# A new order table for the five queues of a two-layer transformer kernel

## The chip, the cores and the metric

One core of one Trainium2 chip. The metric is the device time of one execution in microseconds (us). The profile's span, from the first to the last instruction, is a little shorter than that time.

## What is computed

Two layers with adaptive normalisation (adaLN) over x of shape (8, 512, 128), in float32. Layer 0 has attention with 16 heads of width 8 and rotary positions, and then a mixture of 8 experts of which each token takes 2. Layer 1 has a gated unit whose middle is a 256-wide softmax over channels, and then a feed-forward with GELU. Cut to what matters:

```
h = layernorm(x) * (1 + ca) + sa;  x = x + ga * L0_attn(h)       # qkv, rope, softmax(q k) v, w_out
h = layernorm(x) * (1 + cb) + sb;  x = x + gb * L0_ffn(h)        # top 2 of 8 experts, silu(w0) * w1, wo
h = layernorm(x) * (1 + ca) + sa;  x = x + ga * L1_attn(h)       # own layernorm, qk and hidden, sim = q^T k, softmax, W_out
h = layernorm(x) * (1 + cb) + sb;  x = x + gb * L1_ffn(h)        # 8 slices of tokens, one weight pair each: up, gelu, down
```

The shifts, scales and gates (sa, ca, ga, sb, cb, gb) are rows of silu(c) @ wmod, one set for each of the 8 batches and each layer; each |gate| is at least 0.25.

## The kernel before

The work is cut into 8 batches (b = 0 to 7) of 512 tokens, and each batch into steps of four stages:
- P: normalise x, turn it (xT), scale it (hT), project q and k (proj, three matmuls with high and low parts), rotate on VectorE (rot), split the result into bfloat16 parts (split) and store and reload them as the stacks qs and ks (store, stack). For batch 0 VectorE does steps that GpSimd does later (lo is hp_lo, L1575). Ahead of batch 0 come the weights and the modulation: tanh and silu of c, mod_columns (L921), mod_rows (L933) and on VectorE mod_second (L1557 to L1569), a chain of 18 instructions.
- A, attention: for each of 4 groups of heads, 8 steps max (two matmuls into scores_for_max, L991, then VectorE's TENSOR_REDUCE, L1628), the maxes split and turned into a row that a DMA puts beside the queries (mparts, mT, mrow), 8 steps exp (scores, L1015, then ScalarE's exponential, L1342), 4 steps pv, and pvT and onorm. After the last group oT turns the output and y multiplies it with the gated output weights (L1042).
- B, experts: x1, statistics, xT, gate, top, rank and place find each token's row; eight scatters by indirect DMA on GpSimd (L2043) and one load bring the rows, sorted by expert, as 15 tiles of 128 in four quarters; for each quarter rowT, two units w0 and w1 each (L1083), down (L1115) and a send; the experts' weights come in by a ring of two quarters (fetch). Eight gathers (L2052) and x2 bring the result back.
- C, layer 1: two normalisations, xT, qk, q_and_k on GpSimd (L675 to L680), hid, sim (L1174), softmax, out (L1198), then xT3, four rounds of up (L1225) with GELU, and dn (L1245).

For batch 7 many of C's and B's steps use other banks or other engines (VectorE does x2, the second modulation and q_and_k), since nothing else is left. PSUM has eight banks: two for max, two for exp, one for pv, one for units (expert_units), one for A's and B's small steps (shared_ab), one for P and C (shared_pc). Steps on one bank wait for the reader of the step before on that bank.

The order is written out. INSTANCES says how often each step runs in a batch; SLOTS gives for each engine (pe, act, dve, pool, sp) the place of every instance in that engine's queue. `order_of` sorts them and `walk` emits them:

```
for stage, step, args, b in order:
    do[stage, step](b, *args)
```

The engines run their queues in order and wait by semaphores, which count steps; SyncE's queue holds nearly all DMAs. Which step waits for which bank is worked out from the same order (`bank_waits`), so a new table changes those waits too. The table comes from a search that isn't in the program.

Of the kernel before, what the change touches and what calls it, by code (L numbers as in the profile page):

```python
# [79 lines left out]
        ("C", "out0"): dict(pe=(1, 2, 3, 18, 19, 20, 21, 1146)),  # L80
        ("C", "upb"): dict(pe=(4, 5, 6, 7, 8, 9, 10, 11, 12, 13, 14, 15, 16, 17, 1150, 1152)),
        ("C", "row"): dict(pe=(22, 23, 24, 25, 26, 27, 28, 1088)),
# [1 line left out]
        ("P", "colm"): dict(pe=(37, 38, 39, 40, 41, 42, 43, 44, 45, 46, 47, 48, 49, 50, 51, 52)),
# [2046 lines left out]
```

## Time and profile before

| | |
|---|---|
| runs | 1036.92, 1040.15, 1041.04 us; median 1040.15 |
| the profiled execution | 1039.45 us, its span 1037.6 us |
| mean granted TensorE clock | 0.888 |
| busy, share of the span | TensorE 811.4 us (78%), VectorE 705.1 (68%), ScalarE 578.7 (56%), GpSimd 488.4 (47%) |
| DMA | 116.44 MB, mean 112 GB/s |

PE is TensorE's matmuls, PEld its weight loads, DVE VectorE, ACT ScalarE, POOL GpSimd and SPq SyncE's queue. A busy share is a mean over a start, a middle and an end that differ; the stretches of time say more. In a timeline the bracket behind an instruction is the idle time of its engine just before it and what ended that. The clock is given as a share of 2.4 GHz; 0.5 is 1.2 GHz.

### The profile page before, as it was taken

The numbers are of one execution on the slowest core, as the hardware profiler recorded it, in microseconds if no ns is written. First come the engines' busy times: TensorE is split into PE (matmuls) and PEld (weight loads), VectorE is DVE, ScalarE is ACT, GpSimd is POOL, SyncE is SP. The second block draws the span as 40 slices with busy tenths as digits, with TensorE's granted clock in tenths as the row PEclk, the third lists the DMA queues.
The fourth block names the chain that finished last, engine by engine and source line by source line (L and its number), as shares of the span: only waits on it lengthen the run. The fifth ranks groups of instructions, "written<-read, shape, count | busy, mean of one in ns | idle before, by whom it ended". The sixth has DMA issues, their size and how long they took to land. (4 is left out here: it accounts for less than half of the span.)

```text
span 1037.6 us, 15670 instructions
## 1 busy us (share of the span) xinstructions
PE 811.4 (78%) x4984; PEld 460.5 (44%) x4984; DVE 705.1 (68%) x1394; ACT 578.7 (56%) x915; POOL 488.4 (47%) x623
## 2 busy tenths in 40 slices
PE   0445677697868979999899979998999885875576
PEld 0221123254424544555455346545645564763354
DVE  1656767666758897897898867859785563454663
ACT  1132666564557746785777746775686562452332
POOL 3142103402465557545855591577357648537201
PEclk9855998898989989999999989899999987886686
DMA  6164113616432626446444844161443147051001
GB/s 167 48 187 92 63 29 69 220 43 160 157 124 45 171 92 196 88 139 186 137 79 143 255 108 142 53 187 38 138 140 109 31 140 232 17 155 46 19 12 35
DMA packets 106748, 116.44 MB, mean 112 GB/s; under 512 B 16857, under 2 KB 85337, under 8 KB 105322
## 3 DMA queue, kind: packets, MB, share of 16 engines
q1 hardware_dynamic: 102010, 106.78, 37.1%
q0 software_dynamic: 4096, 8.40, 2.6%
q8 instruction: 41, 0.67, 0.3%
q14 instruction: 41, 0.34, 0.1%
q10 hardware_dynamic: 560, 0.26, 0.1%
HBM read 87.24 MB, written 27.77 MB: 111 GB/s over the span
## 5 line engine op out<-in xcount | busy, mean ns | idle before, releaser
L1628 DVE TENSOR_REDUCE negmax<-scores_for_max 128x2 f32<-128x1024 f32 x252 | 307.6, 1221 | 112.5 <-PE scores_for_max L991 109.3
L1342 ACT ACTIVATE probs<-scores 128x1024 f32<-128x1024 f32 x256 | 261.6, 1022 | 123.3 <-PE scores L1015 122.4
L1025 PE MATMUL weighted_values<-probs,vaug 128*32 128x512 f32 x1024 | 143.9, 635 | 1.9 <-ACT probs L1342 1.9
L1083 PE MATMUL expert_units<-xt,ring 128*128 128x128 f32 x840 | 125.3, 293 | 13.9 <-DVE mu L1785 9.4
L991 PE MATMUL scores_for_max<-ks,qs 48*128 48x512 bf16 x504 | 103.5, 407 | 40.8 <-DVE negmax L1628 37.8
L1083 PEld LDWEIGHTS expert_units<-xt,ring 128*128 128x128 f32 x840 | 108.0, 199 | 57.1 <-issue 51.4
L1015 PE MATMUL scores<-qs,ks 51*128 51x512 bf16 x512 | 103.0, 399 | 34.7 <-ACT probs L1342 25.3
L2043 POOL DMA_INDIRECT xs_d<-xbn,rowpos x64 | 64.0, 1000 | 45.1 <-DVE rowpos L1759 27.8
L2052 POOL DMA_INDIRECT y<-ys_d,rowpos x64 | 64.8, 1013 | 37.9 <-DMA ys_d<-slot_rows 21.2
L991 PEld LDWEIGHTS scores_for_max<-ks,qs 48*128 48x128 bf16 x504 | 24.6, 94 | 126.2 <-DVE negmax L1628 92.6
L1115 PE MATMUL shared_ab<-ring,mu 128*128 128x128 f32 x480 | 66.0, 294 | 1.7 <-ACT xt L1449 0.6
L1115 PEld LDWEIGHTS shared_ab<-ring,mu 128*128 128x128 f32 x480 | 61.2, 206 | 11.7 <-issue 10.9
L1015 PEld LDWEIGHTS scores<-qs,ks 51*128 51x128 bf16 x512 | 25.3, 94 | 78.2 <-ACT probs L1342 45.9
L1992 POOL CAST mpart<-negmax 128x16 bf16<-128x16 f32 x32 | 6.7, 210 | 97.9 <-DVE negmax L1628 97.9
L1385 ACT ACTIVATE th<-expert_units 128x512 f32<-128x512 f32 (+1 forms) x56 | 31.9, 570 | 32.9 <-PE expert_units L1083 32.7
L1778 DVE SCALAR_TENSOR_TENSOR mu<-th,expert_units 128x512 f32<-128x512 f32 (+1 forms) x56 | 36.1, 645 | 13.7 <-ACT th L1385 13.6
L1412 ACT ACTIVATE u<-shared_pc,bhh 128x512 f32<-128x512 f32 x28 | 19.2, 686 | 40.7 <-PE shared_pc L585 24.6
L1785 DVE TENSOR_TENSOR mu<-mu,expert_units 128x512 f32<-128x512 f32 (+1 forms) x56 | 36.2, 647 | 7.6 <-PE expert_units L1083 7.2
L1025 PEld LDWEIGHTS weighted_values<-probs,vaug 128*32 128x32 f32 x1024 | 20.5, 110 | 40.2 <-issue 36.3
L1873 DVE SCALAR_TENSOR_TENSOR u<-u,uz 128x512 f32<-128x512 f32 x28 | 22.1, 790 | 17.5 <-ACT u L1440 17.5
L1449 ACT ACTIVATE xt<-shared_ab,cols 128x512 f32<-128x512 f32 (+1 forms) x32 | 24.0, 749 | 17.7 <-PE shared_ab L1075 17.5
L1245 PE MATMUL shared_pc<-w,kq 128*128 128x128 f32 x224 | 30.8, 295 | 3.1 <-DVE qz L1799 1.4
(323 smaller groups left out, 1570.2 us busy)
## 6 DMA issues: line engine op xcount, KB each, us to landing
ring<-in_experts SPq DMA_DIRECT2D x120, 384.0 KB, 3.9
slot_rows<-xs_d SPq DMA_DIRECT2D x8, 960.0 KB, 5.7
ys_d<-slot_rows SPq DMA_DIRECT2D x24, 256.0 KB, 4.9
parts_d<-parts SPq DMA_DIRECT2D x15, 384.0 KB, 2.8
qs<-parts_d SPq DMA_DIRECT2D x14, 384.0 KB, 5.6
ks<-parts_d SPq DMA_DIRECT2D x14, 384.0 KB, 9.2
w<-in_L_ffn_w SPq DMA_DIRECT2D x16, 256.0 KB, 4.0
parts_d<-parts SPq DMA_DIRECT2D x15, 256.0 KB, 3.0
```

The source lines that it names most:

```text
L991: last = nc.tensor.matmul(max_bank(b, g, n)[:, 512 * m:512 * (m + 1)], qs[at, b % 2, p, t * P:(t + 1) * P], ks[at, b % 2, p, :], start=Tru ...
L1015: last = nc.tensor.matmul(se[:, 512 * m:512 * (m + 1)], ks[at, b % 2, p, kt * P:(kt + 1) * P], qs[at, b % 2, p, :], start=True, stop=True)
L1025: last = nc.tensor.matmul(pv[32 * j:32 * j + 32, :], vaug[:, kt, PAIRS * (j // 2) + GP * g + j % 2, :], probs[:, kt % 2, j % 2, j // 2, :] ...
L1083: last = nc.tensor.matmul(dst[:, at], ring[:, q % RING, j, first + f * P:first + (f + 1) * P], xt[:, q % 2, at], start=True, stop=True)
L1115: last = nc.tensor.matmul(m0[:, at], mu[:, (HALVES * q + f) % 4, at], ring[:, q % RING, j, 2 * HID + f * D:2 * HID + (f + 1) * D], start=( ...
L1342: nc.scalar.activation(probs[:, kt % 2, j, :, :].rearrange("p m s -> p (m s)"), se[:, :], ACT.Exp)\
L1385: nc.scalar.activation(th[:, u % 2, at], w0p(b, u)[:, at], ACT.Tanh, scale=0.5).then_inc(sig["b_tanh"], 1)
L1628: V.tensor_reduce(negmax[:, g % 2, :, n], max_bank(b, g, n)[:, :].rearrange("p (m s) -> p m s", m=2), AX, ALU.max, negate=True)\
L1778: V.scalar_tensor_tensor(out=mu[:, u % 4, at], in0=th[:, u % 2, at], scalar=1.0, in1=w0p(b, u)[:, at], op0=ALU.add, op1=ALU.mult).then_inc ...
L1785: V.tensor_tensor(mu[:, u % 4, at], mu[:, u % 4, at], w1p(b, u)[:, at], ALU.mult).then_inc(sig["b_mu"], 1)
L2043: G.indirect_dma_start(xs_d[:, :], bass.IndirectOffsetOnAxis(ap=rowpos[:, b % 2, c, t:t + 1], axis=0), xbn[:, t, :], None).then_inc(sig["b ...
L2052: G.indirect_dma_start(back[c][:, t, :], None, ys_d[:, :], bass.IndirectOffsetOnAxis(ap=rowpos[:, b % 2, c, t:t + 1], axis=0))\
```

## The change

Only the numbers of SLOTS change; no step, instruction form, size or buffer does. All five queues are touched. The table has one line less, so a line number of the changed kernel is one lower than here (L1042 becomes L1041). Two lines of the diff stand for the rest:

```
-        ("P", "colm"): dict(pe=(37, 38, 39, 40, 41, 42, 43, 44, 45, 46, 47, 48, 49, 50, 51, 52)),
-        ("P", "modpe"): dict(pe=(53, 54, 55, 56, 57, 58, 59, 60)),
-        ("P", "xT"): dict(pe=(61, 65, 69, 196, 309, 426, 567, 690)),
...
+        ("P", "colm"): dict(pe=(37, 39, 40, 41, 42, 43, 44, 45, 46, 47, 48, 49, 50, 51, 52, 53)),
+        ("P", "xT"): dict(pe=(38, 65, 73, 204, 311, 469, 581, 745)),
+        ("P", "modpe"): dict(pe=(54, 56, 57, 58, 59, 60, 61, 62)),
```

**The start, VectorE.** From silu's second pair to the first rotation (y is silu's input there, cols the modulation columns, mu the modulation rows). Before:

```order
L1547 COPY cols<-scores_for_max 128x8
L1548 TENSOR_SCALAR cols<-scores_for_max 128x8
L1655 TENSOR_SCALAR xp<-xp,mv_p,rstd_p 128x128 x4
L1557 COPY mu<-expert_units 8x384
L1557 COPY mu<-weighted_values 8x384
...
L1568 TENSOR_SCALAR th<-th 8x2x128
L1569 TENSOR_TENSOR mu<-th,y 8x2x128
L1575 TENSOR_TENSOR hp_lo<-xp,hp_hi 128x512
L1620 TENSOR_TENSOR rot<-shared_pc,cosT 128x512
```

and now:

```order
L1654 TENSOR_SCALAR xp<-xp,mv_p,rstd_p 128x128 x4
L1546 COPY cols<-scores_for_max 128x2x8
...
L1546 COPY cols<-scores_for_max 128x8
L1547 TENSOR_SCALAR cols<-scores_for_max 128x8
L1574 TENSOR_TENSOR hp_lo<-xp,hp_hi 128x512
L1556 COPY mu<-expert_units 8x384
L1556 COPY mu<-weighted_values 8x384
...
L1567 TENSOR_SCALAR th<-th 8x2x128
L1568 TENSOR_TENSOR mu<-th,y 8x2x128
L1619 TENSOR_TENSOR rot<-shared_pc,cosT 128x512
```

The normalisation of x and hp_lo have moved ahead of the chain on mu. On ScalarE wh_hi has moved ahead of the four steps on late constants, on SyncE the load of W_hidden from behind those constants to ahead of them, and on TensorE the first xT from behind mod_rows to between the two mod_columns. Further on, TensorE's xT of batch 2 goes from ahead of the first max to behind the fourth, and VectorE's first rotation of batch 2 from behind the third max to behind the seventh.

**Around the last y, TensorE.** y is L1042 on ga and pvs; gate is L1051. Before:

```order
L1042 MATMUL shared_ab<-ga,pvs 128x128 x4
L948 MATMUL shared_pc<-ident,xcn 128x128 x4
L1115 MATMUL shared_ab<-ring,mu 128x128 x8
L1225 MATMUL shared_pc<-xdn,w 128x512
L1083 MATMUL expert_units<-xt,ring 128x128 x4
L1146 MATMUL shared_pc<-wqk,xcn 128x256 x2
L1083 MATMUL expert_units<-xt,ring 128x128 x4
L1225 MATMUL shared_pc<-xdn,w 128x512
L1083 MATMUL expert_units<-xt,ring 128x128 x4
L948 MATMUL shared_ab<-ident,xbn 128x128 x4
L1051 MATMUL shared_ab<-gate_w,hb 128x8 x4
```

and now:

```order
L1041 MATMUL shared_ab<-ga,pvs 128x128 x4
L1082 MATMUL expert_units<-xt,ring 128x128 x4
...
L1173 MATMUL shared_pc<-kq 128x256 x8
L1082 MATMUL expert_units<-xt,ring 128x128 x3
L947 MATMUL shared_ab<-ident,xbn 128x128 x4
...
L1114 MATMUL shared_ab<-ring,mu 128x128 x8
L1082 MATMUL expert_units<-xt,ring 128x128 x3
L1197 MATMUL shared_pc<-wos,vg 128x128 x8
L1082 MATMUL expert_units<-xt,ring 128x128 x3
L1050 MATMUL shared_ab<-gate_w,hb 128x8 x4
```

At the last y, batch 5 now stands at its last hid and its sim (L1173), where before it stood at its xT and batch 4 was in its feed-forward. gate now stands behind batch 5's out (L1197). After rank follow xT3, the four up and the first dn of batch 5, and then the first rowT of batch 7; before, rowT stood behind the hid steps of batch 5. sim of batch 6 stands directly behind the last down of batch 7, where before qk, the two dn of batch 5 and the hid steps of batch 6 lay between.

**The last scatters and gathers, GpSimd.** The scatters of batch 7 (L2043), and after them the gathers of batch 6 (L2052). Before:

```order
L2043 DMA xs_d<-xbn,rowpos 1920x128 x7
L675 TENSOR_TENSOR kq<-qz,gam 128x512
L676 TENSOR_TENSOR kq<-qz,gam 128x512
L678 TENSOR_TENSOR kq<-kq,bet 128x512
L680 TENSOR_TENSOR kq<-kq,bet 128x512
L2043 DMA xs_d<-xbn,rowpos 1920x128
L2018 TENSOR_TENSOR w<-w,cgb 128x512
```

and now:

```order
L2028 TENSOR_TENSOR x<-x,b 128x512
L2042 DMA xs_d<-xbn,rowpos 1920x128 x8
L2051 DMA y<-ys_d,rowpos 128x128 x8
L631 TENSOR_TENSOR y<-y,pw 128x512
L632 TENSOR_TENSOR y<-y,pw 128x512
```

The four steps of q_and_k have gone from between the scatters. The gathers of batch 7 likewise: two of them stood ahead of the first q_and_k of batch 6, one between the two and five behind; now all eight stand behind both.

## Rows read from the trace of the kernel before

**Rows 1.** Busy time by stretch: us, PE, PEld, DVE, ACT, POOL, PEclk, DMA, GB/s

```profile
0.00:72.00 72.00, 21.43 (x68) 12.40 (x68) 31.73 (x86) 14.62 (x30) 22.54 (x23) 0.79 0.50 134
...
239.00:339.00 100.00, 76.09 (x488) 37.57 (x488) 69.02 (x129) 56.11 (x82) 47.68 (x67) 0.88 0.43 111
...
434.00:535.00 101.00, 96.71 (x661) 54.16 (x661) 85.99 (x163) 72.12 (x114) 59.52 (x80) 1.00 0.56 146
...
723.00:832.00 109.00, 97.18 (x642) 59.85 (x640) 73.50 (x172) 74.14 (x125) 61.54 (x81) 0.97 0.36 103
...
881.00:930.00 49.00, 41.11 (x248) 35.77 (x246) 24.59 (x63) 25.86 (x50) 23.80 (x28) 0.82 0.29 88
930.00:970.00 40.00, 21.81 (x82) 15.83 (x80) 18.48 (x38) 7.34 (x14) 21.85 (x20) 0.66 0.16 47
```
**Rows 2.** Timeline of the start: start us, us, engine line op [idle before]

```profile
23.63 0.69 DVE L1596 TENSOR_TENSOR wh_lo<-otok,wh_hi 128x512 fp32r<-128x512 f32 x1 [19.37 <-ACT wh_hi L1282]
...
27.45 0.16 DVE L1524 SCALAR_TENSOR_TENSOR y<-y 128x8 f32<-128x8 f32 x1
...
36.04 0.55 DVE L1557 COPY mu<-expert_units 8x384 f32<-8x384 f32 x1 [3.30 <-PE scores L933]
...
43.51 0.67 DVE L1575 TENSOR_TENSOR hp_lo<-xp,hp_hi 128x512 fp32r<-128x512 f32 x1
...
46.01 0.69 DVE L1620 TENSOR_TENSOR rot<-shared_pc,cosT 128x512 f32<-128x512 f32 x1 [1.83 <-PE shared_pc L585]
...
71.58 0.61 PE L991 MATMUL scores_for_max<-ks,qs 48*128 48x512 bf16 x2
...
90.68 0.64 PE L1015 MATMUL scores<-qs,ks 51*128 51x512 bf16 x2
```
**Rows 3.** Groups of instructions by line: the reductions of max on VectorE

```profile
L1628 DVE TENSOR_REDUCE negmax<-scores_for_max 128x2 f32<-128x1024 f32 x252 | 307.6, 1221 | 112.5 <-PE scores_for_max L991 109.3 <-POOL mpart L1998 2.3
```
**Rows 4.** Timeline of TensorE, 825 to 868 us: steps at the full clock

```profile
825.87 2.05 PE L1115 MATMUL shared_ab<-ring,mu 128*128 128x128 f32 x16
...
840.30 1.10 PE L1146 MATMUL shared_pc<-wqk,xcn 128*128 128x256 f32 x4 [0.56 <-ACT u L1440]
...
842.59 1.02 PE L1225 MATMUL shared_pc<-xdn,w 128*128 128x512 f32 x2
...
866.76 0.47 PE L583 MATMUL shared_pc<-n_hi,wh_lo 128*128 128x512 f32 x1 [0.87 <-DVE qz L1799]
...
867.30 0.40 PE L585 MATMUL shared_pc<-n_hi,wh_hi 128*128 128x512 f32 x1
```
**Rows 5.** Timeline from the last y to batch 7's normalisation, four engines' rows by time

```profile
832.49 1.13 PE L1042 MATMUL shared_ab<-ga,pvs 128*128 128x128 f32 x8 [1.59 <-ACT pvs L1297]
...
853.09 1.12 POOL L2043 DMA_INDIRECT xs_d<-xbn,rowpos  x1 [11.08 <-DVE rowpos L1759]
...
866.90 1.01 POOL L2043 DMA_INDIRECT xs_d<-xbn,rowpos  x1 [0.16 <-issue]
...
881.02 1.06 PE L1075 MATMUL shared_ab<-ident,slot_rows 128*128 128x128 f32 x4
...
914.57 3.75 PE L1083 MATMUL scores<-xt,ring 128*128 128x128 f32 x16 [4.78 <-issue]
...
930.01 0.37 SPq L845 DMA_DIRECT2D ys_d<-slot_rows  x1
...
932.24 1.10 POOL L2052 DMA_INDIRECT y<-ys_d,rowpos  x1 [1.81 <-DMA ys_d<-slot_rows]
...
953.93 0.94 POOL L2052 DMA_INDIRECT y<-ys_d,rowpos  x1 [0.30 <-issue]
...
955.14 6.21 PE L1174 MATMUL shared_pc<-kq 128*128 128x256 f32 x16 [1.45 <-ACT uz L1413]
...
963.82 1.04 POOL L1937 TENSOR_TENSOR rstd_c<-rstd_c,nhalf 128x4 f32<-128x4 f32 x1 [6.78 <-DVE rstd_c L1611]
...
971.20 1.08 DVE L1655 TENSOR_SCALAR xcn<-x,mv_c,rstd_c 128x128 f32<-128x128 f32 x4
```

More of the change, by code:

```diff
@@ L79 @@
 SLOTS = {
[L80 to L82 removed]
+        ("C", "out0"): dict(pe=(1, 2, 17, 18, 19, 20, 21, 1142)),
+        ("C", "upb"): dict(pe=(3, 4, 5, 6, 7, 8, 9, 10, 11, 12, 13, 14, 15, 16, 1150, 1152)),
+        ("C", "row"): dict(pe=(22, 23, 24, 25, 26, 27, 28, 1092)),
         ("P", "wT"): dict(pe=(29, 30, 31, 32, 33, 34, 35, 36)),
[L84 removed]
@@ new lines @@
+        ("B", "oT"): dict(pe=(176, 286, 407, 542, 678, 816, 958, 1077)),
+        ("B", "y"): dict(pe=(179, 299, 410, 546, 684, 837, 962, 1079)),
+        ("B", "xT"): dict(pe=(195, 312, 424, 568, 707, 851, 976, 1085)),
+        ("B", "gate"): dict(pe=(200, 317, 434, 572, 709, 856, 981, 1091)),
+        ("B", "rank"): dict(pe=(208, 326, 440, 577, 713, 861, 995, 1094)),
+        ("B", "rowT"): dict(pe=(245, 248, 270, 291, 378, 382, 399, 428, 512, 514, 536, 552, 644, 647, 668, 690, 781,
+        783, 800, 821, 906, 910, 926, 948, 1031, 1034, 1045, 1059, 1101, 1103, 1108, 1113)),
@@ new lines @@
+        694, 696, 698, 713, 714, 716, 718)),
+        ("C", "sim"): dict(pe=(474, 595, 728, 874, 983, 1083, 1133, 1148)),
+        ("C", "out"): dict(pe=(484, 605, 736, 882, 990, 1089, 1134, 1153)),
+        ("C", "xT3"): dict(pe=(496, 624, 753, 895, 1001, 1095, 1135, 1154)),
+        ("C", "up"): dict(pe=(499, 513, 523, 531, 629, 638, 646, 656, 757, 768, 778, 788, 898, 905, 913, 922, 1004,
+        1011, 1019, 1027, 1096, 1097, 1098, 1099, 1136, 1137, 1140, 1145, 1155, 1156, 1157, 1158), act=(277, 286, 293,
@@ new lines @@
+        ("P", "silu"): dict(act=(18, 19, 20, 21, 22, 23, 24, 25, 26, 27, 28, 29, 30, 31, 32, 33), dve=(74, 84, 85, 86,
+        87, 88, 89, 90, 91, 92, 93, 94, 95, 96, 97, 98)),
+        ("P", "hT"): dict(act=(34, 41, 46, 111, 170, 260, 332, 439)),
+        ("P", "split"): dict(act=(36, 39, 43, 47, 52, 65, 122, 128, 185, 198, 276, 296, 360, 385, 454, 468), dve=(131,
+        136, 138, 139, 146, 147, 148, 149, 150, 151, 152, 153, 154, 155, 156, 157), pool=(8, 9, 21, 25, 30, 33, 54,
+        57, 76, 80, 116, 129, 158, 170, 199, 207)),
@@ L293 @@
-        ("P", "stack"): dict(sp=(44, 48, 55, 71, 86, 106, 127, 149)),
-        ("B", "fetch"): dict(sp=(59, 60, 66, 67, 76, 77, 89, 92, 95, 99, 110, 112, 116, 122, 133, 134, 138, 142, 153,
-        154, 160, 162, 172, 176, 178, 181, 190, 192, 195, 199, 203, 204)),
-        ("B", "rows"): dict(sp=(61, 80, 100, 124, 146, 165, 184, 201)),
-        ("B", "send"): dict(sp=(69, 70, 74, 78, 90, 91, 96, 98, 111, 113, 117, 123, 136, 137, 139, 143, 155, 156, 161,
-        163, 174, 177, 179, 183, 191, 193, 196, 200, 205, 206, 207, 209)),
@@ new lines @@
+        ("B", "logits"): dict(dve=(255, 314, 377, 465, 549, 641, 722, 794)),
+        ("B", "top"): dict(dve=(256, 315, 378, 466, 550, 642, 724, 795)),
+        ("B", "place"): dict(dve=(260, 320, 381, 469, 553, 645, 733, 796)),
+        ("B", "weights"): dict(dve=(264, 350, 441, 517, 605, 681, 758, 805)),
+        ("C", "stats"): dict(dve=(353, 436, 520, 609, 685, 762, 807, 841)),
+        ("C", "stats2"): dict(dve=(361, 448, 527, 618, 693, 766, 813, 845)),
+        ("C", "qks"): dict(dve=(379, 384, 459, 467, 542, 547, 625, 632, 702, 706, 772, 774, 819, 823, 851, 854)),
@@ new lines @@
+        ("C", "rstd"): dict(pool=(93, 132, 172, 215, 247, 280, 309, 333)),
+        ("C", "rstd2"): dict(pool=(97, 137, 176, 219, 250, 283, 313, 334)),
+        ("C", "lo"): dict(pool=(101, 141, 181, 222, 254, 285, 315, 316)),
+        ("C", "rstd3"): dict(pool=(115, 155, 195, 235, 259, 289, 330, 336)),
+        ("P", "load"): dict(sp=(1, 26, 43, 56, 68, 88, 111, 137)),
+        ("P", "raw"): dict(sp=(2, 4, 5, 6, 7, 8, 9, 10)),
+        ("P", "late"): dict(sp=(3, 11, 12, 13, 14, 15, 16, 17)),
+        ("B", "blank"): dict(sp=(18, 19, 20, 21, 22, 23, 24, 25)),
@@ new lines @@
+        ("P", "stack"): dict(sp=(44, 48, 55, 67, 86, 109, 132, 155)),
+        ("B", "fetch"): dict(sp=(59, 61, 69, 72, 76, 78, 90, 93, 95, 99, 112, 115, 117, 121, 134, 139, 141, 144, 156,
+        161, 162, 165, 175, 178, 183, 185, 193, 196, 200, 201, 206, 209)),
+        ("B", "rows"): dict(sp=(63, 82, 101, 124, 147, 168, 187, 202)),
+        ("B", "send"): dict(sp=(70, 71, 77, 79, 91, 92, 96, 100, 113, 114, 118, 123, 136, 138, 143, 145, 158, 159,
+        164, 167, 176, 177, 182, 184, 194, 195, 198, 199, 207, 208, 210, 211)),
```

272 lines of the change are left out of this document (119 added, 153 removed), and 100 rows, old and new, of tables (SLOTS, act).

## The prediction

> **What bounds the kernel now.** I read the busy times by stretch first [rows 1], then the timeline of the start [rows 2], then the timeline from the last attention to the end [rows 5]. Three regimes show. In the first 72 us TensorE is busy for 21.43 us: one batch's set-up runs from engine to engine and nothing lies beside it. In the middle the kernel is full: from 434 to 535 us TensorE is busy for 96.71 of 101 us and VectorE for 85.99, and from 723 to 832 us still 97.18 of 109. From 832 us, when the last attention is done, it is a chain again: 21.81 of 40 us between 930 and 970. So an order can win in three ways: shorten the start, take work out of the last 205 us into the middle, or shorten the chain there. It can't win much in the middle, where TensorE has some 4 to 12% left.
>
> **The start.** Before, VectorE's first step after its memsets is wh_lo, and it waits 19.37 us for ScalarE's wh_hi, which stands behind the rescaling of the late constants [rows 2]. Split weights and silu stand behind it, so silu starts at 27.45. In the new order W_hidden is loaded fourteen transfers earlier and wh_hi is ScalarE's first step. But the tanh that silu needs still stands on ScalarE behind the late constants, and wh_hi, the last step ahead of it before, was done at 23.6. With a third of a us for the tanh and as much for the hand-over, silu starts at about 24.2: 3.3 us earlier, not 10.
> The larger edit is that hp_lo now stands ahead of the chain of 18 instructions on the modulation rows. Before, that chain starts at 36.04 and hp_lo follows at 43.51, the projection waits for it, and the rotation starts at 46.01. Now the projection can run beside the chain. The chain waits for TensorE's mod_rows and starts 3.3 us earlier, at 32.7; it takes 43.51 - 36.04 = 7.5 us, and the rotation starts at 40.2 instead of 46.01: 5.8 us earlier. What hides hp_lo and the projection (2.5 us) is those 7.5 us; without that cover they come back.
> Two more edits count before the first scores. TensorE's xT of batch 2 moves behind the fourth max; before, the first max stood behind it and started at 71.58. And the rotation of batch 2 moves from behind the third max to behind the seventh. The first scores for exp start at 90.68 before, after eight maxes, their split and a transfer. The rotation gives 5.8 us (lower end); a first max at about 60.5, as early as its stack can be there after that, would give 11 (upper end). I take 8.5, about half way, because the rotation (2.1 us on VectorE) still stands ahead of the eighth max. Once attention runs alone, a max comes every 1.7 us: 1221 ns of reduction and about 0.49 for the hand-over with TensorE, 109.3 us of such waits in all [rows 3]. The order doesn't change that, so the gain is carried on.
>
> **The middle.** Counted in the order, fourteen TensorE steps that came after the last attention's output product (L1042, step y) now stand ahead of it: one down, two units, the two dn, three hid, two qk, three up and one xT, and nothing went the other way. A unit is half a down's matmuls and a dn as many as a down; xT is four transposes, as rowT [rows 4, 5]: 2.05 + 2 x 1.03 + 2 x 2.05 + 3 x 0.94 (866.76 to 867.70) + 2 x 1.10 + 3 x 1.02 + 1.06 = 17.4 us. TensorE is busy for 89% of the time there at the end and for 96% at best [rows 1]; at 92% they take 19 us. The lower end is 10: part of them fills idle time. The upper end is 27: VectorE has 91 pairs of maxes back to back in the new order against 81, each with the 0.49 us that the hand-over costs [rows 3], and queues may stall behind new waits. TensorE's changes between tile shapes (48 or 51 rows, 128x32 and full) fall from 904 to 884. In the rows full matmuls follow each other across such a change with no gap of their own over 0.1 us, so this is worth 0 to 2 us, and I take 0. The Trainium skill says in "TensorEngine Tiling (Array Packing)", Key Properties, that a change of tiling mode drains the engine. The trace has the engine 96% busy through such changes, so by that rule the sum would stay within those same 2 us.
> So y starts at 832.49 - 8.5 + 19 = 843.
>
> **From the last y to the end.** Before this takes 1037.6 - 832.5 = 205.1 us. By pieces [rows 5]:
> (a) y to the first scatter, 20.6 us before. Now gate stands behind sim and out of batch 5. TensorE's own list from y to rank is y, four units ahead of sim and behind out and hid (5.8 us), sim (3.1 us, half of what 955.14 shows at the half clock, to 6.2; I take 3.7, as attention has only just ended and the clock is high there), in the wait for the softmax a down, xT and three units (5.7), then out 2, gate 1, two steps that open batch 7's banks 2, a down of three tiles 1.5 and rank: about 21.5. Rank to scatter is 2.4 us: 24, so 3.4 more.
> (b) First scatter to rowT, 27.9 us before. The eighth scatter came at 866.90, 13.8 us after the first, because q_and_k (four element-wise steps on GpSimd) stood ahead of it. Now all eight follow each other, each 0.94 and 0.30 of issue as the last gather shows, 8.7 in all: 5.1 us less. Before, TensorE also came to rowT late, from the hid steps, by up to 2.8 us. Now the whole feed-forward of batch 5 up to dn stands ahead of rowT, four rounds of up with two ScalarE and two VectorE steps at about 0.7 us each and their hand-overs, near 4 us a round (an estimate from the 0.7 us of such steps [rows 2]), and 4 for transposes and dn: 20 us, against 27.9 - 7.9 = 20 for scatters and row load. That ties; I take 20, 7.9 less.
> (c) rowT to the last send, 49.0 before. sim of batch 5 stood in it (6.2 us at the half clock, as batch 6's at 955.14) and its out (some 2 us, of which I count one): 7.2 less. Parts of batch 6 come in, in the wait for the third weight fetch, and I let them be hidden there (if not, 3 us).
> (d) Last send to the normalisation of batch 7 (L1655 at 971.20), 41.2 us before. The gathers began 2.2 us after the send and were spread by two q_and_k until 953.93; the normalisation then waited for batch 6's out, whose sim began at 955.14. Now the gathers are together, the last 2.2 + 7 x 1.24 = 10.9 us after the send; from there to the statistics' end it was 964.86 - 953.93 = 10.9 (963.82 and its 1.04). That makes 21.8. Batch 6 has its xT before the second down of batch 7 and its sim right behind the last down, and from sim to the normalisation it was 971.20 - 955.14 = 16.1 us: it is ready in time unless its hid steps are more than 5 us late. Two chains so close seldom meet well, so I add 3: 24.8, that is 16.4 less.
> (e) The rest, 66.4 us, is the same list with small swaps: 0.
> Sum: +3.4 - 7.9 - 7.2 - 16.4 = -28.1. The span is 843 + 205.1 - 28.1 = 1020.0 us, and with the 1.85 us around it (1039.45 - 1037.6) 1021.9: **1022 us**. The profiled execution of before is 0.7 us below the median of the runs, so that is 1.7% below the median.
>
> **Rivals.**
> 1. *Batch 7's own chain decides the tail.* None of the fourteen steps was on it. If (a) to (d) stay as long as they were, because gate now stands behind out of batch 5 and rowT behind its feed-forward, then y's later place is a plain loss: 1039.45 - 8.5 + 19 = 1050 us, slower. For it: the whole softmax of batch 5 with its two crossings to ScalarE now lies inside (a). Against it: before, the normalisation of batch 7 was ready and waited for batch 6. It decides from the point where the tail shrinks by less than 5.3 us.
> 2. *The half clock eats the tail's gain.* The granted clock is 0.82 from 881 to 930 and 0.66 from 930 to 970 [rows 1]. With fourteen steps fewer TensorE waits more, above all between rank and rowT. Sixteen matmul records of units take 3.75 us at 1.2 GHz (914.57), those of a down 2.05 at 2.4 GHz [rows 4, 5]. Batch 7's units are 120 such records: all at the lower level they cost 7.5 x 1.7 = 13 us, and the downs, half as many and partly slow already, some 1 more: 1022 + 14 = 1036, no change. The Trainium skill, "TensorE: Matmul & The Clock Gate", What's actually happening, calls the throttled clock the default that activity lifts; by that rule the thinner tail runs lower, and the trace agrees as far as its thinnest stretch, 930 to 970, has its lowest clock there.
> 3. *The gain at the start is absorbed.* If the middle can't carry it on, because its queues stall behind new waits, the 8.5 us are gone and the moved steps cost their upper 27: 1022 + 8.5 + 8 = 1038.5, no change again. For it: ten more pairs of maxes back to back. Against it: from 239 to 339 us TensorE is busy for only 76.09 of 100 us, so there is room [rows 1].
> 4. *The middle is better packed as well.* At the lower end of 10 us and 11 us at the start: 1022 - 9 - 2.5 = 1010.
>
> **How the numbers follow.** A measurement here can tell about 0.5% from no change, 5.2 us. Forecast 0.58 and rival 4 0.10 are faster: 0.68. Rival 2 with 0.10 and rival 3 with 0.06 make 0.16 for no change. Rival 1 has 0.16. The range goes from 1004 (rival 4 without the 3 us I added for the two chains, and 3 less in (a)) to 1045, which leaves out most of rival 1 and little else.
>
> **What would show it.** Rotation of batch 0 at 39 to 40 us, first max at 60 to 65, first exp scores near 80 to 82: the start. y (L1041 then) at 838 to 848 us: the middle. Eight scatters in under 10 us, rowT within 46 us of y, and the last gather less than 15 us after the last send: the tail. I am wrong if y comes after 851, if more than 200 us follow it, or if the clock after y is below 0.7 in most stretches.

## The result and the profile after

The changed kernel takes 999.59 us (median of 10 runs, 991.04 to 1008.22), the kernel before 1038.39 (median of 10 beside it, 1035.94 to 1042.16): 0.9614 of the time, 95% interval 0.958 to 0.9648. The ratio goes by the fast executions alone, eight of the ten here, since 1006.55 and 1008.22 us were slow ones; the two medians alone give 0.963. The kernel is faster by 38.8 us by the medians, where 17.5 were forecast against the profiled execution, and 999.59 lies below the range of 1004 to 1045. The profiled execution took 1002.27 us, its span is 1000.5 and its mean granted clock 0.906 (before 1037.6 and 0.888).

The start, in the timeline of the changed kernel (start us, us, engine, line; idle time before and what ended it):

```profile
28.21 0.69 DVE L1574 TENSOR_TENSOR hp_lo<-xp,hp_hi 128x512 fp32r<-128x512 f32 x1 [0.33 <-ACT hp_hi L1314]
32.41 0.55 DVE L1556 COPY mu<-expert_units 8x384 f32<-8x384 f32 x1 [3.51 <-PE scores L932]
39.57 0.67 DVE L1619 TENSOR_TENSOR rot<-shared_pc,cosT 128x512 f32<-128x512 f32 x1
...
60.07 0.61 PE L990 MATMUL scores_for_max<-ks,qs 48*128 48x512 bf16 x2 [0.52 <-DMA ks<-parts_d]
...
78.71 0.61 PE L1014 MATMUL scores<-qs,ks 51*128 51x512 bf16 x2
```

Against [rows 2] the chain on the modulation rows starts 3.6 us earlier, the rotation 6.4, TensorE's first max 11.5 and the first scores for exp 12.0.

The tail, in the timelines of TensorE, GpSimd and VectorE: the last y, the first and the last scatter, the first rowT of batch 7, a dn of batch 5 behind it, the first and the last gather, the normalisation of batch 7 and its sim:

```profile
830.08 1.13 PE L1041 MATMUL shared_ab<-ga,pvs 128*128 128x128 f32 x8
...
854.32 1.11 POOL L2042 DMA_INDIRECT xs_d<-xbn,rowpos  x1 [0.17 <-issue]
...
863.46 0.96 POOL L2042 DMA_INDIRECT xs_d<-xbn,rowpos  x1 [0.30 <-issue]
...
873.84 1.06 PE L1074 MATMUL shared_ab<-ident,slot_rows 128*128 128x128 f32 x4
884.11 3.75 PE L1244 MATMUL shared_pc<-w,kq 128*128 128x128 f32 x16 [9.22 <-DVE x L1897]
...
926.54 1.08 POOL L2051 DMA_INDIRECT y<-ys_d,rowpos  x1 [9.80 <-DMA ys_d<-slot_rows]
...
935.42 0.94 POOL L2051 DMA_INDIRECT y<-ys_d,rowpos  x1 [0.30 <-issue]
...
944.09 1.11 DVE L1654 TENSOR_SCALAR xcn<-x,mv_c,rstd_c 128x128 f32<-128x128 f32 x4 [1.13 <-POOL rstd_c L1936]
...
963.95 3.69 PE L1173 MATMUL shared_ab<-ring 128*128 128x256 f32 x16 [0.80 <-DVE ring L677]
```

The last y comes 2.4 us earlier than in [rows 5], although fourteen more steps of TensorE lie ahead of it, and 170.4 us follow it instead of 205.1. The eight scatters take 9.1 us where they took 13.8. Stretches by windows (TensorE, its weight loads, VectorE, ScalarE, GpSimd busy; granted clock, DMA share, GB/s): the middle of the kernel before, then the middle of the changed kernel and its tail in five pieces between the rows just shown:

```profile
100.00:832.50 732.50, 633.67 (x4196) 338.37 (x4192) 548.80 (x1037) 480.80 (x733) 371.81 (x503) 0.95 0.43 120
...
100.00:830.00 730.00, 638.82 (x4233) 342.37 (x4231) 545.37 (x1046) 489.48 (x749) 390.57 (x513) 0.96 0.44 123
...
830.00:854.30 24.30, 19.84 (x136) 16.70 (x137) 15.63 (x65) 10.81 (x24) 5.52 (x9) 1.00 0.09 28
854.30:873.80 19.50, 11.72 (x24) 5.46 (x25) 5.54 (x8) 7.67 (x13) 13.22 (x13) 0.50 0.83 266
873.80:926.50 52.70, 38.14 (x251) 34.37 (x250) 22.40 (x47) 20.57 (x36) 31.65 (x32) 0.86 0.30 89
926.50:944.10 17.60, 6.63 (x26) 5.00 (x24) 9.32 (x33) 3.44 (x9) 12.12 (x14) 0.59 0.21 56
944.10:1000.50 56.40, 38.57 (x152) 23.65 (x150) 34.52 (x83) 20.30 (x37) 4.06 (x4) 0.80 0.08 22
```

Over its whole middle TensorE was busy for 86.5% before and is for 87.5% now. Where the middle got its time shows in what the trace of before has and this one has not. These are all waits of TensorE over 3 us between 100 and 800 us in the kernel before, from its timeline:

```profile
196.90 0.61 PE L1015 MATMUL scores<-qs,ks 51*128 51x512 bf16 x2 [3.43 <-DMA qs<-mrow]
254.62 1.62 PE L1083 MATMUL expert_units<-xt,ring 128*128 128x128 f32 x6 [4.80 <-DVE mu L1785]
300.38 0.61 PE L1015 MATMUL scores<-qs,ks 51*128 51x512 bf16 x2 [6.21 <-ACT probs L1342]
381.30 0.61 PE L991 MATMUL scores_for_max<-ks,qs 48*128 48x512 bf16 x2 [3.69 <-DVE negmax L1628]
618.14 0.61 PE L1015 MATMUL scores<-qs,ks 51*128 51x512 bf16 x2 [5.05 <-DMA qs<-mrow]
```

That is 23.2 us. The changed kernel has no such wait over 3 us in that stretch. Behind the first, second, third and fifth stands a transfer, though only two name one. Ahead of 254.62 VectorE had stood for ga (L1687, the gated output weights of the next batch), ahead of 300.38 ScalarE for a store of parts, each with attention's steps queued behind it (timelines of VectorE and ScalarE, before):

```profile
250.97 0.29 DVE L1687 TENSOR_TENSOR ga<-wo0T,ga 128x128 f32<-128x128 f32 x1 [3.89 <-DMA ga<-mod_d]
...
298.78 0.63 ACT L1367 ACTIVATE parts<-rem 128x512 bf16<-128x512 f32 x1 [6.76 <-DMA parts_d<-parts]
```

### The profile page after: what moved, and what is told of

Read it like the earlier page. It is cut to its first block and busy times, and to the rows that moved or that the text cites. A ratio compares the mean times of both kernels' runs of the same rounds, so it can differ in the third digit from the quotient of the medians.

```text
span 1000.5 us, 15671 instructions
## 1 busy us (share of the span) xinstructions
PE 799.4 (80%) x4984; PEld 445.6 (45%) x4984; DVE 694.2 (69%) x1394; ACT 581.3 (58%) x915; POOL 489.0 (49%) x623
## 5 line engine op out<-in xcount | busy, mean ns | idle before, releaser
L990 PE MATMUL scores_for_max<-ks,qs 48*128 48x512 bf16 x504 | 104.4, 411 | 43.1 <-DVE negmax L1627 38.8
L1014 PE MATMUL scores<-qs,ks 51*128 51x512 bf16 x512 | 104.1, 403 | 17.6 <-ACT probs L1341 16.0
L2042 POOL DMA_INDIRECT xs_d<-xbn,rowpos x64 | 66.3, 1036 | 37.0 <-DVE rowpos L1758 19.1
L1114 PE MATMUL shared_ab<-ring,mu 128*128 128x128 f32 x480 | 61.1, 280 | 2.5 <-DVE mu L1784 0.9
L1114 PEld LDWEIGHTS shared_ab<-ring,mu 128*128 128x128 f32 x480 | 56.3, 191 | 14.1 <-issue 9.2
L1014 PEld LDWEIGHTS scores<-qs,ks 51*128 51x128 bf16 x512 | 25.4, 95 | 66.6 <-ACT probs L1341 41.9
L1224 PE MATMUL shared_pc<-xdn,w 128*128 128x512 f32 x56 | 39.1, 786 | 10.5 <-ACT u L1439 5.7
L1777 DVE SCALAR_TENSOR_TENSOR mu<-th,expert_units 128x512 f32<-128x512 f32 (+1 forms) x56 | 36.1, 645 | 13.3 <-ACT th L1384 13.1
L1244 PEld LDWEIGHTS shared_pc<-w,kq 128*128 128x128 f32 x224 | 29.4, 212 | 19.5 <-issue 12.6
```

What stands on the lines that cost most here:

```text
L990: last = nc.tensor.matmul(max_bank(b, g, n)[:, 512 * m:512 * (m + 1)], qs[at, b % 2, p, t * P:(t + 1) * P], ks[at, b % 2, p, :], start=Tru ...
L1014: last = nc.tensor.matmul(se[:, 512 * m:512 * (m + 1)], ks[at, b % 2, p, kt * P:(kt + 1) * P], qs[at, b % 2, p, :], start=True, stop=True)
L1114: last = nc.tensor.matmul(m0[:, at], mu[:, (HALVES * q + f) % 4, at], ring[:, q % RING, j, 2 * HID + f * D:2 * HID + (f + 1) * D], start=( ...
L1224: nc.tensor.matmul(m1[:, :], w1[:, at], nt3, start=True, stop=True).then_inc(sig["c_up"], 1)
L1244: last = nc.tensor.matmul(m1[:, at], gl[:, c, at], w2[:, c, :], start=(c == 0), stop=(c == FCH - 1))
L2042: G.indirect_dma_start(xs_d[:, :], bass.IndirectOffsetOnAxis(ap=rowpos[:, b % 2, c, t:t + 1], axis=0), xbn[:, t, :], None).then_inc(sig["b ...
```

## Experiments

The kernels are made of the two tables alone. "The order of before up to X, then the new one" means: on each queue first what that kernel had started by X, in its order, and then all that is left, in the other's. In the diffs a row is stage.step arguments@batch in the queue of the named engine. Line numbers differ by some from kernel to kernel. Each time stands beside runs of the kernel before on the same chip, and the ratio is to those. A difference to the changed kernel is one of medians (its own is 999.59 us) taken in different measurements; with the intervals of both ratios it is good to some 5 to 9 us.

**1 and 2: the start alone, and taken back.**

```diff
 start_new: all queues, up to the first A.exp@0
-order of before
+new order
 start_old: the same, from the changed kernel
-new order
+order of before
```

> The kernel before with the start of the new order: all five queues follow the new table up to the first scores for exp of batch 0, and the table of before for all that is left. In the profiles the first scores for exp come at 90.7 us before and at 78.7 with the new order. Theory A, the start is a term of its own and is carried to the end: first exp scores at 78 to 80, 1038.4 - 12 to - 8 = 1026 to 1030 us. Theory B, the middle of before absorbs it, since its stalls hang on transfers and on full queues: 1036 to 1040 us, the last y still near 832.

> The changed kernel with the start of before: the old table up to the first scores for exp of batch 0, the new one from there. Theory A, the start is worth 8 to 12 us wherever it stands: 999.6 + 8 to + 12 = 1008 to 1012 us. Theory B, absorbed: within 3 us of 999.6. If start_new shows nothing and this shows 8 to 12, the gain of the start needs the new middle behind it.

Measured: start_new 1029.27 us, 0.9889 (0.9835 to 0.9943); start_old 1015.94, 0.9776 (0.9723 to 0.9829). Theory A: the start alone brings 9.2 us, and taking it back costs 16.3, more than expected. Of the 12.0 us at the first scores for exp, start_new's profile has 9.0 left at the first oT (146.4 us against 155.4) and 7.2 at the last. In it the last oT (ScalarE's copy ahead of y) is at 824.6 against 831.8, and its stalls of 3.1 to 6.5 us at 248, 292, 373 and 613 are the old ones; so most of the lead of the start goes through the old middle.

**3 and 4: the tail's order, and the front's.**

```diff
 tail_new: all queues, behind the last B.y@7
-order of before
+new order (the fourteen steps then stand first)
 tail_old: from the changed kernel, behind B.y@7
-new order
+order of before (the fourteen steps are done)
```

> The kernel before up to its last y (with some 3 us more), then the new order for all that is left. The fourteen TensorE steps that the change took ahead of the last y lie behind it again. Theory A, the order of the tail is worth most of the 34.7 us that the tail lost, and the fourteen steps (17.4 us) find place in its waits or cost up to their length: 1038.4 - 34.7 = 1004 to 1021 us. Theory B, the tail is shorter because the fourteen steps are gone from it: 1035 us or more.

> The changed kernel up to its last y, then the order of before for what is left, without the fourteen steps, which are done. Theory A, the tail's own order counts: scatters and gathers spread again, sim of batch 6 late, qk of batch 7 behind its hid steps; 15 to 30 us slower than the changed kernel, 1015 to 1030 us. Theory B, the moved steps count: within 5 us of 999.6.

Measured: tail_new 1050.37 us, 1.0123 (1.0071 to 1.0175); tail_old 1023.62, 0.9862 (0.9809 to 0.9915). tail_new is in theory B's range and tail_old in theory A's, so neither theory holds alone. From last y to end, by the profiles: 205.1 us with old front and old tail, 194 with the new front alone (1020.4 - 826), 215 with the new tail alone (1048.1 - 833.5), 170.4 with both. The fourteen steps are worth 11 us where the tail keeps its order. The new tail's order costs 9.5 us if they aren't done, and brings 24 if they are: in tail_new the first scatter comes at 901.7, 68 us after y, behind steps that the new order takes as done. That they cause the whole loss was not isolated.

**5 and 6: qk of batch 7 ahead of its hid steps.** The new order from the normalisation of batch 7 on:

```diff
 TensorE, end_new (end_old: the reverse, from the changed kernel)
-C.up 0@6, C.xT@7, C.hid 0,2@7, C.up 1@6, C.hid 1,3@7, C.qk 0,1@7, C.up 2@6, ..., C.sim@7
+C.up 0,1@6, C.xT@7, C.qk 0@7, C.up 2@6, C.qk 1@7, ..., C.hid 0,2@7, C.up 3@6, C.hid 1,3@7, C.sim@7
```

> The kernel before up to the normalisation of batch 7 (L1655 at 971.20 in its profile), then the new order for what is left: the qk steps of batch 7 and their four element-wise steps stand ahead of its hid steps. Before, 66.4 us follow that normalisation, with the whole new order 56.4. Theory A, this swap is worth the ten: 66.4 falls to 56 to 59 us and the time to 1028 to 1031 us. Theory B, the ten come from TensorE's clock and from what else is left to do there: 1036 to 1040 us, and sim of batch 7 still some 27 us after the normalisation.

> The changed kernel up to the normalisation of batch 7 (944.09), then the order of before. Theory A: sim of batch 7 comes 27 us after that normalisation instead of 20, 7 to 10 us slower, 1007 to 1010 us. Theory B: within 3 us of 999.6.

Measured: end_old 1007.7 us, 0.9719 (0.9665 to 0.9773), 8.1 more than the changed kernel (10.9 by the ratios): theory A. In its profile 64.4 us follow the normalisation of batch 7, in the changed kernel 56.4; sim of batch 7 comes 26.9 us after the normalisation, in the changed kernel 19.9:

```profile
941.05 1.12 DVE L1664 TENSOR_SCALAR xcn<-x,mv_c,rstd_c 128x128 f32<-128x128 f32 x4 [1.13 <-POOL rstd_c L1946]
...
968.00 5.77 PE L1183 MATMUL shared_ab<-ring 128*128 128x256 f32 x16 [3.43 <-DVE ring L687]
```

end_new: 1036.88 us, 0.9978 (0.9946 to 1.0009): nothing for certain, as theory B had it, and sim of batch 7 comes 27.3 us after the normalisation, but not for theory B's reason. In end_new's timeline of VectorE, between the two normalisations of batch 7:

```profile
974.19 0.69 DVE L664 TENSOR_TENSOR hc<-hc,crow 128x512 f32<-128x512 f32 x1
982.22 0.69 DVE L1883 SCALAR_TENSOR_TENSOR u<-u,uz 128x512 f32<-128x512 f32 x1 [7.34 <-ACT u L1450]
982.83 0.86 DVE L1613 BATCH_NORM_STATS2 stats_c<-hc 128x6 f32<-128x128 f32 x4
```

The new order puts a step of batch 6's feed-forward (L1883) ahead of batch 7's second statistics, because there batch 6 is early. In the old front it is late, and VectorE stands 7.34 us for it, as much as the swap would bring. So end_new doesn't show the swap alone; the swap's 8 us are shown only behind the rest of the new order.

**7 and 8: the four stalls, removed and put back.**

```diff
 stalls4, from the kernel before
 VectorE: -A.wog@2 behind A.max 1,5@2      +behind A.max 3,1@2
 ScalarE: -P.split 1@4 behind A.exp 2,0,0@2 +behind A.exp 2,1,0@2
 SyncE:   -B.rows@0, A.mrow 2@1            +A.mrow 2@1, B.rows@0
 SyncE:   -P.stack@7, A.mrow 0@6           +A.mrow 0@6, P.stack@7
 putback, from the changed kernel
 VectorE: -A.wog@2 behind A.max 3,1@2      +behind A.max 2,4@2
 ScalarE: -P.split 1@4 behind A.exp 2,3,0@2 +behind A.exp 2,1,0@2
 SyncE:   -A.mrow 2@1, B.fetch 1@0         +B.fetch 1@0, A.mrow 2@1
 SyncE:   -A.mrow 0@6, P.store 1@7, C.outp@2, P.stack@7
          +P.store 1@7, C.outp@2, P.stack@7, A.mrow 0@6
```

(Four rows are moved in each; the text on record says five for stalls4. In putback VectorE's step goes five maxes earlier and ScalarE's four exps, where the texts on record say six and five.)

> The kernel before with five rows moved against four stalls of its middle, in which TensorE stood still for 3.4, 4.8, 6.2 and 5.1 us (at 197, 255, 300 and 618 us) because a queue waited for a transfer: VectorE's step on the gated output weights 12 maxes later, ScalarE's split of batch 4 two exps later (which can take away about half of its stall), and two rows of the maxes ahead of a large load on SyncE's queue. Theory A, the stalls are what made the middle of before slow: 12 to 17 us of waits go, y comes at 815 to 822, 1022 to 1028 us. Theory B, attention is paced by the maxes anyhow and catches up: 1036 to 1040 us, y still near 832.

> The changed kernel with the same rows moved the other way as far as the order allows: VectorE's step on the gated weights 6 maxes earlier, ScalarE's split of batch 4 five exps earlier, and the two rows of maxes behind a load. Theory A: stalls of 3 to 6 us come back in the middle and the time rises to 1006 to 1015 us. Theory B: the rest of the new order covers them, within 3 us of 999.6.

Measured: stalls4 1034.57 us, 0.9966 (0.994 to 0.9991), a gain of 3.6 us, next to theory B, although its last oT came at 827.3 us. putback 1032.64 us, 0.9931 (0.989 to 0.9973): 33 us slower than the changed kernel, twice theory A's upper end. The waits of TensorE came back, the last one larger than before (putback's timeline):

```profile
181.47 0.61 PE L1024 MATMUL scores<-qs,ks 51*128 51x512 bf16 x2 [3.86 <-DMA qs<-mrow]
245.86 0.61 PE L1000 MATMUL scores_for_max<-ks,qs 48*128 48x512 bf16 x2 [6.57 <-DVE negmax L1637]
284.97 0.61 PE L1024 MATMUL scores<-qs,ks 51*128 51x512 bf16 x2 [4.67 <-ACT probs L1351]
639.66 0.61 PE L1024 MATMUL scores<-qs,ks 51*128 51x512 bf16 x2 [13.04 <-DMA qs<-mrow]
```

In stalls4 the two with mrow were gone, the others had taken a new name (its timelines of VectorE and ScalarE):

```profile
256.88 0.87 DVE L1613 BATCH_NORM_STATS2 stats_p<-xp 128x6 f32<-128x128 f32 x4 [5.36 <-DMA xp<-in_L_attn_x]
...
304.15 0.63 ACT L1377 ACTIVATE parts<-rem 128x512 bf16<-128x512 f32 x1 [3.41 <-DMA parts_d<-parts]
```

VectorE no longer stood for ga but for the next load behind it, and ScalarE still for the same store. In these two places the row that waits had been moved, the transfer had not.

**9 and 10: one of the places, and the two others.**

```diff
 putback_one: only A.mrow 0@6 behind P.stack@7
 putback_two: only A.wog@2 and P.split 1@4 as in putback
```

> The changed kernel with one row moved: on SyncE's queue the maxes of group 0 of batch 6 go behind the four loads of batch 7's stacks, as before. In putback TensorE stood still for 13.0 us there. Theory A, that one place is the largest part of putback's 33 us, and TensorE pays it in full, with a stretch at the half clock behind it: 12 to 20 us, 1012 to 1020 us. Theory B, one late transfer is caught up by the end of the attention and only the four together cost: within 6 us of 999.6.

> The changed kernel with the two other moves of putback alone: VectorE's step on the gated weights of batch 2 six maxes earlier and ScalarE's split of batch 4 five exps earlier; in putback TensorE stood still for 6.6 and 4.7 us there. Theory A: 8 to 14 us, 1008 to 1014 us. Theory B: under 5 us, since five batches of attention follow in which it can be caught up.

Measured: putback_one 1018.08 us, 0.9794 (0.9716 to 0.9872), 18.5 more than the changed kernel: theory A. putback_two 1020.44 us, 0.9793 (0.9727 to 0.9858), 20.8 more, above theory A's 14. The attention that follows them caught up neither. The place in putback_one, SyncE first, then TensorE:

```profile
613.29 0.81 SPq L798 DMA_DIRECT2D qs<-parts_d  x2
614.14 0.89 SPq L798 DMA_DIRECT2D ks<-parts_d  x2
615.07 1.50 SPq L813 DMA_DIRECT2D qs<-mrow  x2
...
625.13 0.61 PE L1024 MATMUL scores<-qs,ks 51*128 51x512 bf16 x2 [11.88 <-DMA qs<-mrow]
```

**11: the transfers moved as well.**

```diff
 stalls5, stalls4 and
 SyncE: -P.stack@3, A.load@2, P.load@4   +P.load@4, P.stack@3, A.load@2
 SyncE: -B.rows@1, P.store 0@4           +P.store 0@4, B.rows@1
```

> The kernel before as in stalls4, and two more rows on SyncE's queue: the load of x for batch 4 ahead of the load of the stacks, and the store of batch 4's first part ahead of the load of batch 1's sorted rows. In stalls4 two stalls had only taken another name: VectorE waited for that x instead (5.4 us), and ScalarE for that store (3.4). Theory A, all four stalls go now (19.5 us) and the time with them: 1020 to 1028 us. Theory B, the rest of the old middle paces it: within 3 us of the 1034.6 of stalls4.

Measured: 1019.65 us, 0.9826 (0.9766 to 0.9885): theory A. Of the five waits only that at 381 is left over 3 us (3.73 us at 372), and the last oT is at 813.8 us against 831.8. Six rows of the old table bring nearly half of the whole gain.

**12: how far the lead goes.**

```diff
 newto4: all queues, up to B.oT@4
-order of before
+new order
```

> The new order up to the end of attention of batch 4, the old one for all that is left. At that place the changed kernel is 16 us ahead of before (518.3 against 534.6). Theory A, the lead is real and kept: 1038.1 - 16 to - 12, 1022 to 1026 us. Theory B, beyond the start it is borrowed, from steps of other stages that the new order does later: 1028 to 1032 us, like start_new (1029.3).

Measured: 1033.34 us, 0.9921 (0.9883 to 0.9958), theory B or a little above it. A wait of 6.45 us came with the seam (at 534 us), and the old one for mrow is there in part (3.11 us at 620), so the run says little on how much of the 16 us was borrowed.

**13: start and stalls together.**

```diff
 combo: the rows of start_new and of stalls5
```

> The kernel before with the start of the new order (as start_new) and the six rows of stalls5, and else the old order. Its last y was 8 us earlier in start_new's profile and 18 in stalls5's. Theory A, the last y of the changed kernel is the sum of three terms, start, stalls, and fourteen more steps: here the third is missing, so y comes at 804 to 809 us and the time is 1038.4 - 9.2 - 19.4 = 1010, within 4. Theory B, start and stalls are the same idle time counted twice (an earlier start meets other transfers): 1016 to 1022 us.

Measured: 1006.6 us, 0.9672 (0.9604 to 0.974): theory A. The two terms add up, 32 us of the 38.8, without one of the fourteen steps moved and with the old tail. So what else is new in the middle and the tail adds only some 7 us to start and stalls when taken together, hardly more than such a difference is good to. Its profiled execution was the slowest of its four, 1016.42 us, with the last oT at 809.0.

**14 to 16: the wait in the new tail.** The wait of 9.22 us at 884.11 stands between rowT and the units of batch 7. VectorE's addition (C.fin 0@5, L1897) stood behind the routing weights (B.weights@7), which waited 10.83 us for GpSimd.

```diff
 fin_first, VectorE, from the changed kernel
-B.weights@7, C.fin 0@5, C.stats@6, C.fin 1@5, B.w0 0,1@7, B.w1 0,1@7
+C.fin 0,1@5, B.weights@7, C.stats@6, B.w0 0,1@7, B.w1 0,1@7
 units_first, VectorE, and C.xn@6 on ScalarE also behind B.w0 1@7
+C.fin 0,1@5, B.w0 0,1@7, B.w1 0,1@7, B.weights@7, C.stats@6
 new_again: the changed kernel
```

> The changed kernel with two rows moved on VectorE: the two last additions of batch 5 (C.fin, L1897) go ahead of batch 7's routing weights (B.weights, L1765), which wait for GpSimd's combination of batch 6 and so held TensorE for 9.2 us between the first rowT of batch 7 and its units. Theory A, that wait is the reason why rowT to the first gather took 52.7 us instead of 44: 7 to 10 us faster than the changed kernel, 990 to 993 us. Theory B, the units then wait for their weights or the slower clock, or the gathers' chain: within 3 us of 999.6.

> The changed kernel once more, beside the two others. Its last y stood at 830.1 us in its profile, and in tail_old and end_old, which have the same order up to there, near 826 and 824. Theory A, this is the moment at which TensorE's clock first rises in the first 120 us and its later dips: y between 822 and 832, and earlier where the clock rises earlier. Theory B, it is noise of the transfers, without relation to the clock.

> The changed kernel as in fin_first, and the other three rows that waited for GpSimd's combination of batch 6 ahead of batch 7's first units behind them: on VectorE the routing weights and the statistics of batch 6, on ScalarE the normalisation of batch 6 (9.5 us in fin_first). Theory A, the units of batch 7 are the chain that sets the end here: in this version no wait of 9 us is left between rowT and the second quarter, the first gather comes 44 to 47 us after rowT and the time is 991 to 996 us. Theory B, batch 6's own chain, now a few us later, decides: within 3 us of the changed kernel (999.6 and 1003.1 in two measurements) or slower.

Measured: new_again 1003.13 us, 0.966 (0.958 to 0.9741), its last oT at 826.5 us, inside theory A's 822 to 832; that milestone and the clock are taken up in the last section. fin_first 1001.37, 0.9673 (0.9586 to 0.9761): theory B, no gain. The wait is the same, one quarter later, and names another row, since ScalarE's normalisation of batch 6 stood for GpSimd too (fin_first's timeline of TensorE):

```profile
883.84 3.75 PE L1092 MATMUL scores<-xt,ring 128*128 128x128 f32 x16 [9.33 <-DVE mu L1787]
```

units_first 997.93 us, 0.958 (0.9545 to 0.9616), beside 0.9614 (0.958 to 0.9648) for the changed kernel: not told apart. The first units now start at 881, but the fourth rowT waits 4.99 us for ScalarE, which itself stood 6.32 us for GpSimd's statistics of batch 6 (L1957), and the first gather comes 51.8 us after the first rowT, with 52.7 before the edit. The time is theory B's: batch 6's chain through GpSimd still holds that stretch. But one thing more stands in it that no run moved: the weights of the third quarter are fetched only when the first down is done (900.67 us in the changed kernel, after SyncE's queue stood 10.1 us for it), and the units of that quarter start at 909.01. How much of the 52 us is batch 6's chain and how much this fetch stays open. No version here is faster than the changed kernel for certain.

## Why the prediction was wrong, point by point

**The start, -8.5: right in mechanism, a little small.** hp_lo, projection and rotation came as worked out: the chain at 32.41 (32.7), the rotation at 39.57 (40.2). The first max came at 60.07 (60 to 65), just ahead of the earliest that I had allowed it (60.5), and from there to the first exp scores it took 18.6 us where it had taken 19.1. So these came at 78.7, not at 80 to 82: 12.0 us, above the upper end of 11, and the rotation for which I had taken 2.5 us off cost nothing visible. "So the gain is carried on" was too much: start_new has 7.2 us of the 12.0 left at its last oT. The two errors nearly cancel, and the run with this part alone shows 9.2 us in the time.

**The middle, +19: the step that failed.** "Counted in the order, fourteen TensorE steps ... now stand ahead of it" is right; their price no run shows alone. In all six profiles that share the changed kernel's order up to the last y, the last oT is at 826.0 on average (820.9 to 831.5). combo, which has start and stalls but not the steps, has it at 809.0 in its profiled execution, the slowest of its four, and by an estimate near 799 in its median one (1006.6 - 1.85 - 205.6, its own tail in the profile). So the steps and all else that differs between these two middles cost 17 to 27 us together, inside the forecast's ends of 10 and 27. What was missing is a term of its own, which the prediction put at nothing with "It can't win much in the middle": the old order's stalls, -18 us of y (831.8 to 813.8 in stalls5). I took the middle as full from two windows at 96 and 89% and gave better packing 9 us and a chance of 0.10 (rival 4). But [rows 1] had TensorE at 76.09 of 100 us from 239 to 339. I read that as room to catch up in, and two of the stalls lie in it: 4.80 and 6.21 of its 23.9 us of standing still, and a granted clock of 0.50 and 0.55 in the 5 us behind them. With that term, and with the 7 to 12 us of the start that reach this far, the sum is 832.5 - 12 - 18 + 19 = 821.5 to 832.5 - 7 - 18 + 19 = 826.5; measured 830.1 in the profile of the changed kernel and 826.8 on average over the six. Of the 19.5 us between the forecast span of 1020.0 us and the measured 1000.5, 12.9 lie ahead of the last y and 6.6 behind it. The changes between TensorE's tile shapes, taken at 0, weren't isolated. The forecast also set "queues may stall behind new waits" as a cost of the new order, where the old order had the queues that stalled.

**From the last y to the end, -28.1: -34.7.** (a) 24.2 us (24 forecast) and (b) 19.5 (20) came as worked out, the eight scatters in 9.1 us. (c) and (d) together, from rowT to the normalisation of batch 7, took 70.3 instead of 66.6: the gathers' part was 17.6 us after the first of them (22.6 forecast, with the 3 us for two chains that seldom meet well, which were not needed), but rowT to the first gather took 52.7 instead of 44, with the wait of 9.22 us on C.fin in it. fin_first and units_first show that the wait stands for GpSimd's combination of batch 6: with the rows moved it comes back under another name. (e), "the same list with small swaps: 0", failed: 56.4 us instead of 66.4. With qk of batch 7 ahead of its hid steps sim comes 7.1 us nearer, 8.1 us in the time by end_old. And the stretch from sim to out took 13.3 us at a granted clock of 1.00, where it had taken 19.1 at 0.68 (sim 3.69 us, before 5.19; out 2.05, before 3.78). Behind out 2.9 us are lost again. The forecast had neither term.

**The rivals.** Rival 1 needed a tail that shrinks by less than 5.3 us; it shrank by 34.7. tail_new shows what it would have looked like: the same tail order with the fourteen steps not done is 12 us slower than before. Rival 2, the half clock: the pieces of the tail have 1.00, 0.50, 0.86, 0.59 and 0.80, over all 0.79 from the last y to the end where it was 0.77. The thin stretch from scatter to rowT did fall to 0.50, as it said, and the dn at its end and the one behind the wait take 3.78 and 3.75 us; but batch 7's first units, from 888.51 on, took 1.95 to 2.02 us for sixteen records, the higher level again. Rival 3, absorbed: start_new and start_old rule it out. Rival 4 had the right place and half the size: 9 us let go in the middle, where the stalls alone are 18.

**Why both errors had one sign.** Each came from taking a stretch of the old order as given, the stalls of the middle and the list of the end, and pricing only the moved steps against it.

## What to carry to other kernels

A window in which the busiest engine falls from 96 to 76% holds single long waits: read each over 3 us, with the row that stands at the head of the late engine's queue and the transfer behind it, before calling the stretch full or roomy. Ask which transfer stands ahead of the one waited for on its queue: small transfers that an engine soon needs go ahead of large ones, and moving only the row that waits, while the transfer stays where it is, passed the wait on to the next row (stalls4, a gain of 3.6 us). And an order is good only for the state that it is reached in: the new tail alone made the old kernel 12 us slower (tail_new).

## What the runs showed of the hardware

A small transfer issued behind large ones reached its reader late. In putback_one the maxes (two transfers of 6 KB, issued at 615.07 us) stood behind four loads of 384 KB that were issued in the 1.8 us ahead of them, and TensorE went on with them at 625.13, 10 us later; in the changed kernel the same row is issued ahead of those loads, at 611.47, and TensorE's next scores for exp follow at 616.03 without a wait. Part of the price is the order of SyncE's queue itself, which in putback_one first stood 3.0 us for a store to land before it issued the loads. The Trainium skill, "DMA: Bandwidth & Descriptors", Queues, rings and completion order, says that each DMA engine takes the descriptors of a ring in their order; the trace agrees with that, with those 10 us beside it.

The moment at which TensorE's clock first comes back to the higher level differs from execution to execution, and little of the difference is caught up. Here are three windows of fin_first and then of units_first, whose orders are the same up to the last y:

```profile
72.00:90.00 18.00, 13.01 (x62) 2.92 (x62) 11.88 (x11) 8.58 (x10) 6.96 (x11) 0.67 0.58 133
90.00:120.00 30.00, 20.51 (x132) 4.65 (x128) 20.52 (x20) 17.86 (x21) 4.18 (x11) 0.94 0.16 54
120.00:155.00 35.00, 26.27 (x185) 8.43 (x187) 27.15 (x42) 23.37 (x30) 5.82 (x18) 1.00 0.30 56
```

```profile
72.00:90.00 18.00, 12.77 (x46) 2.61 (x46) 11.26 (x12) 6.54 (x8) 6.80 (x9) 0.50 0.57 125
90.00:120.00 30.00, 22.64 (x112) 4.49 (x112) 18.24 (x19) 15.89 (x19) 3.98 (x10) 0.71 0.19 59
120.00:155.00 35.00, 27.48 (x152) 6.54 (x150) 21.16 (x21) 18.43 (x22) 2.28 (x9) 0.76 0.17 34
```

The first oT is at 142.2 us in the one and at 154.2 in the other, the last at 820.9 and 831.5. The other executions of this order lie between (143.2 and 822.7, 148.5 and 825.2, 149.5 and 826.5, 148.5 and 829.3), and so does their granted clock from 90 to 120 us (0.94 in the first, 0.77 in the three others). The last pair has the same start as the second and ends 4.1 us later, so the start isn't all of it. Over the executions of the changed kernel the shortest span, 989.2 us, has the mean clock 0.915 and the longest, 1006.4, has 0.89. This may be part of why the changed kernel's times spread over 17 us where those of before spread over 6 beside them; but in another measurement 25 runs of before spread over 13 (1032.62 to 1045.97), and the link wasn't tested. What triggers the clock's return was not tried either. What else it means is that a single profile places a milestone here to some 5 us only.

The wait at 381 us of the kernel before, which stayed in every run with the old middle and is gone in the changed kernel, seems to have another cause. Here is VectorE's row ahead of it, and GpSimd's ahead of that:

```profile
375.85 1.27 POOL L678 TENSOR_TENSOR kq<-kq,bet 128x512 f32<-128x512 f32 x1
376.02 4.08 DVE L1828 SCALAR_TENSOR_TENSOR qz<-u,uz 128x512 f32<-128x512 f32 x1 [0.50 <-POOL kq L676]
377.08 1.25 POOL L680 TENSOR_TENSOR kq<-kq,bet 128x512 f32<-128x512 f32 x1
378.30 1.25 POOL L1966 TENSOR_TENSOR rem<-rot 128x512 f32<-128x512 f32 x1
```

The step takes 4.08 us where its 14 have a median of 0.92 (and 4.09, 4.10 and 4.08 us in the same place of stalls4, stalls5 and combo), while GpSimd does one element-wise step after another. The Trainium skill, "GPSIMD Engine Reference", Specifications, has the two engines share an SBUF interface, with contention for VectorE's instructions with two SBUF inputs, as this one; the row agrees, but that it is the cause was only argued.
